# Two stages of a transformer kernel: first products placed ahead of the stage boundary

## The edit

Five moves:

- Linear attention's batch 0 gets its transposed input and its q/k projection in bank 1, and its v and natural k in bank 2; later batches stay in banks 7 and 6. TensorE issues the transposition and the q/k projection (`pe_early`) right behind stage a's transposed result, without waiting for its division.
- Phases 0, 1 and 2 of the expert layer's batch 2 go before, between and behind these: phases 0 and 1 in bank 0, phase 2 in bank 5, behind linear attention's v projection. Batch 3's phases 0, 1 and 2 stay where both stood, alone.
- ScalarE and VectorE take the matching copies at those places; both expert batches' GELU stays in one place.
- In stage a's last batch the expert outputs (phase 5) of batches 0 and 1 both stood at step 13; batch 1's goes to step 15.
- GpSimd computes linear attention's features of batch 0 before, not behind, the root of stage a's batch 3.

```diff
@@ expert phase 0
-            if m >= 2:
+            if m > 2:
                 pe.wait_ge(up["summed"], m - 1)
@@ linear attention
-    ps_v, ps_kn = c["psum"][:, 6, 0:SEQ], c["psum"][:, 6, SEQ:SEQ + P]
-    ps_qk, ps_xt = c["psum"][:, 7], c["psum"][:, 7, 0:SEQ]
+    ps_v = lambda n: c["psum"][:, 6 if n else 2, 0:SEQ]
+    ps_kn = lambda n: c["psum"][:, 6 if n else 2, SEQ:SEQ + P]
+    ps_qk = lambda n: c["psum"][:, 7 if n else 1]
+    ps_xt = lambda n: ps_qk(n)[:, 0:SEQ]
...
-    def pe_start():
-        pe.wait_ge(weights, n_weights)
-        transpose_x(0)
-        project_qk(0)
+    def pe_early(k):
+        if k == 0:
+            pe.wait_ge(weights, n_weights)
+            transpose_x(0)
+        else:
+            project_qk(0)
+
+    def pe_start(side):
         project_v(0)
+        side(0)
         pe_state(0)
+        side(1)
         transpose_x(1)
         project_qk(1)
         scores(0, 0)
@@ places in stage a's last batch, all three engines
-        in_a = dict(zip((6, 7, 8, 11, 12, 13), range(6))).get
+        in_a = dict(zip((6, 7, 8, 11, 12), range(5))).get
+        result_in_a = {13: 0, 15: 1}
@@ GpSimd
+            b["features"](0)
             a["up"]["root"](3, twice=True)
-            b["features"](0)
             f["norm"](3)
@@ ScalarE
             a["act_finish"]()
+            f["act_phase"](2, 0, bank(0))
             b["act_start"]()
             def in_b_first(s):
-                for p in ((0,), (2,), (3,))[s]:
-                    f_pair(1, p)
+                if s == 0:
+                    f["act_phase"](3, 0, f_bank[3])
+                else:
+                    f_pair(1, s + 1)
@@ VectorE
             dve.wait_ge(f["up"]["measured"], 2)
+            f["dve_phase"](2, 1, bank(0))
             b["dve_start"]()
             def in_b_first(s):
-                for p in ((1,), (4, 5))[s]:
-                    f_pair(1, p)
                 if s == 0:
+                    f["dve_phase"](3, 1, f_bank[3])
                     r["split_table"]()
+                else:
+                    for p in (4, 5):
+                        f_pair(1, p)
@@ TensorE
+            a["pe_finish"](0)
+            pe.wait_ge(a["m_done"], B * NH)
+            f["pe_phase"](2, 0, bank(0))
             pe.wait_ge(f["up"]["summed"], 2)
-            a["pe_finish"]()
-            pe.wait_ge(a["f_done"], B)
-            pe.wait_ge(a["o_done"], NG * B)
+            a["pe_finish"](1)
+            b["pe_early"](0)
+            f["pe_phase"](2, 1, bank(0))
+            b["pe_early"](1)
             pe.wait_ge(a["co_done"], B * NH // 2)
             pe.wait_ge(a["ce_done"], B * NH // 2)
-            b["pe_start"]()
+
+            def in_b_start(k):
+                if k == 0:
+                    f["pe_phase"](2, 2, bank(5))
+                else:
+                    pe.wait_ge(a["f_done"], B)
+
+            b["pe_start"](in_b_start)
             def in_b_first(s):
                 ...
-                if s < f["PHASES"]:
+                if s < 3:
+                    f["pe_phase"](3, s, f_bank[3])
+                elif s < f["PHASES"]:
                     f_pair(1, s)
```

More of the change, by code:

```diff
@@ L593, in pe_batch, with pe_finish @@
         side(NH)
-    def pe_finish():
-        values(last, NG - 1)
-        transpose_out(last)
+    def pe_finish(k):
+        if k == 0:
+            values(last, NG - 1)
+        else:
+            transpose_out(last)
     return dict(
@@ L863, in copy_xt @@
             act.wait_ge(v_ps, n - 1)
-        act.activation(xt[:, n % 2], ps_xt, ACT.Copy).then_inc(xt_sb, 1)
+        act.activation(xt[:, n % 2], ps_xt(n), ACT.Copy).then_inc(xt_sb, 1)
     def relu_qk(n):
@@ L870, in relu_qk @@
             act.wait_ge(qk_sb, 2 * n)
-        act.activation(raw[:, 0, :], ps_qk[:, 0:SEQ], ACT.Relu, bias=bqk[:, 0:1]).then_inc(raw_done, 1)
-        act.activation(raw[:, 1, :], ps_qk[:, SEQ:2 * SEQ], ACT.Relu, bias=bqk[:, 1:2]).then_inc(raw_done, 1)
+        act.activation(raw[:, 0, :], ps_qk(n)[:, 0:SEQ], ACT.Relu, bias=bqk[:, 0:1]).then_inc(raw_done, 1)
+        act.activation(raw[:, 1, :], ps_qk(n)[:, SEQ:2 * SEQ], ACT.Relu, bias=bqk[:, 1:2]).then_inc(raw_done, 1)
         act.wait_ge(raw_done, 2 * n + 1)
@@ L929, in natural @@
             dve.wait_ge(av_done, NG * (n - 1))
-        dve.tensor_tensor(va[:, u, :, :, 0:DH], ps_v.rearrange("p (t h d) -> p t h d", t=TPB, h=NH), by_head(bv[:, :]),
+        dve.tensor_tensor(va[:, u, :, :, 0:DH], ps_v(n).rearrange("p (t h d) -> p t h d", t=TPB, h=NH), by_head(bv[:, :]),
                           ALU.add).then_inc(v_sb, 1)
@@ L933, in natural @@
             dve.wait_ge(kv_ps, n)
-        dve.tensor_tensor(kn[:, :], ps_kn, bk_row[:, :], ALU.add).then_inc(kn_sum, 1)
+        dve.tensor_tensor(kn[:, :], ps_kn(n), bk_row[:, :], ALU.add).then_inc(kn_sum, 1)
         dve.wait_ge(kn_sum, n + 1)
@@ L1008, in transpose_x @@
         pe.wait_ge(xh_done, n + 1)
-        if later(n):
+        if later(n, 2):
             pe.wait_ge(raw_done, 2 * n)
         for t in range(TPB):
-            ins = pe.transpose(ps_xt[:, t * P:(t + 1) * P], xh[:, t, :], c["ident"][:, :])
+            ins = pe.transpose(ps_xt(n)[:, t * P:(t + 1) * P], xh[:, t, :], c["ident"][:, :])
         ins.then_inc(xt_ps, 1)
@@ L1016, in project_qk @@
         pe.wait_ge(xt_sb, n + 1)
-        pe.matmul(ps_qk[:, 0:SEQ], wq[:, :], xt[:, n % 2], start=True, stop=True)
-        pe.matmul(ps_qk[:, SEQ:2 * SEQ], wk[:, :], xt[:, n % 2], start=True, stop=True).then_inc(qk_ps, 1)
+        pe.matmul(ps_qk(n)[:, 0:SEQ], wq[:, :], xt[:, n % 2], start=True, stop=True)
+        pe.matmul(ps_qk(n)[:, SEQ:2 * SEQ], wk[:, :], xt[:, n % 2], start=True, stop=True).then_inc(qk_ps, 1)
     def project_v(n):
@@ L1025, in project_v @@
         for t in range(TPB):
-            pe.matmul(ps_v[:, t * P:(t + 1) * P], xt[:, n % 2, t * P:(t + 1) * P], wv[:, :], start=True, stop=True)
-        pe.matmul(ps_kn, xt[:, n % 2, 0:P], wk[:, :], start=True, stop=True).then_inc(v_ps, 1)
+            pe.matmul(ps_v(n)[:, t * P:(t + 1) * P], xt[:, n % 2, t * P:(t + 1) * P], wv[:, :], start=True, stop=True)
+        pe.matmul(ps_kn(n), xt[:, n % 2, 0:P], wk[:, :], start=True, stop=True).then_inc(v_ps, 1)
     def pe_state(n):
@@ L1154, in linear_attention_stage @@
         norm=norm, features=features, act_start=act_start, act_batch=act_batch, act_finish=act_finish, dve_start=dve_start,
-        dve_batch=dve_batch, dve_finish=dve_finish, pe_start=pe_start, pe_batch=pe_batch, pe_finish=pe_finish, f_done=f_done, m_done=m_done,
+        dve_batch=dve_batch, dve_finish=dve_finish, pe_early=pe_early, pe_start=pe_start, pe_batch=pe_batch, pe_finish=pe_finish, f_done=f_done, m_done=m_done,
         o_done=o_done, y_used=y_used, kv_sb=kv_sb, xt_sb=xt_sb, raw_done=raw_done, v_sb=v_sb, kn_sum=kn_sum)
@@ L2450, in f_phase, with f_in_a @@
                 phase(m, p, bank(m - 2) if k == 3 and p < 3 else f_bank[m])
-        in_a = dict(zip((6, 7, 8, 11, 12, 13), range(6))).get
+        in_a = dict(zip((6, 7, 8, 11, 12), range(5))).get
+        result_in_a = {13: 0, 15: 1}
+        def f_in_a(phase, s):
+            if s in result_in_a:
+                m = result_in_a[s]
+                phase(m, 5, f_bank[m])
+            elif in_a(s) is not None:
+                for m in range(2):
+                    phase(m, in_a(s), f_bank[m])
         in_r_first = {1: 3, 3: 4, 5: 5}.get
@@ L2585, in _ @@
             for n in range(B):
-                a["act_batch"](n, whole_pair(f_pair, 0, in_a) if n == last else nothing)
+                a["act_batch"](n, (lambda s: f_in_a(f["act_phase"], s)) if n == last else nothing)
             a["act_finish"]()
+            f["act_phase"](2, 0, bank(0))
             b["act_start"]()
             def in_b_first(s):
-                for p in ((0,), (2,), (3,))[s]:
-                    f_pair(1, p)
+                if s == 0:
+                    f["act_phase"](3, 0, f_bank[3])
+                else:
+                    f_pair(1, s + 1)
             def in_b_last(s):
@@ L2625, in _ @@
             for n in range(B):
-                a["dve_batch"](n, in_a_first if n == 0 else whole_pair(f_pair, 0, in_a) if n == last else nothing)
+                a["dve_batch"](n, in_a_first if n == 0 else (lambda s: f_in_a(f["dve_phase"], s)) if n == last else nothing)
             a["dve_finish"]()
             dve.wait_ge(f["up"]["measured"], 2)
+            f["dve_phase"](2, 1, bank(0))
             b["dve_start"]()
             def in_b_first(s):
-                for p in ((1,), (4, 5))[s]:
-                    f_pair(1, p)
                 if s == 0:
+                    f["dve_phase"](3, 1, f_bank[3])
                     r["split_table"]()
+                else:
+                    for p in (4, 5):
+                        f_pair(1, p)
             def in_b_last(s):
@@ L2705, in in_a_last @@
                     pe.wait_ge(a["f_done"], last)
-                if in_a(s) is not None:
-                    f_pair(0, in_a(s))
```

(18 more changed lines are left out.)

## The program it belongs to

```python
# a: softmax(q k^T / sqrt(dk) + bias) v, 16 heads of width 8, 256 positions
x = x + _L0_attn_a_ref(_layernorm(x), ...)
# f: every token takes its best expert
logits = xt @ Wg.T
top1 = jnp.argmax(logits, axis=-1)
h = gelu((xhat * s_e + b_e) @ w1 + bb1); out = h @ w2 + bb2     # kept where top1 == e
x = x + _L0_ffn_ref(_layernorm(x), ...)
# b: q, k = relu(.) + 1e-6; causal sums of k v^T
num = jnp.einsum('bhld,bhlde->bhle', q, kv)
den = jnp.maximum(jnp.einsum('bhld,bhld->bhl', q, k_cum)[..., None], DEN_EPS)
out = num / den                                                  # then out @ out_w.T + out_b
x = x + _L0_attn_b_ref(_layernorm(x), ...)
```

## The kernel as it stood

| | before |
|---|---|
| median of 3 runs | 566.3 us (563.02 to 568.46) |
| the profiled execution, its own time | 567.37 us |
| its span, slowest core (6) | 565.6 us |
| spans of the cores | 559.0 to 565.6 us; only cores 5 and 6 above 559.5 |
| mean granted TensorE clock | 0.957 on cores 5 and 6, 0.968 to 0.977 on the others |
| busy, core 6 | TensorE 491.3 us (87%), VectorE 360.5 (64%), ScalarE 326.1 (58%), GpSimd 223.0 (39%) |
| chain that ended last | TensorE 64%, VectorE 14%, ScalarE 11%, issue 6% |

### Profiler output for the unedited kernel

The page is one execution under the profiler, slowest core; times in us unless marked ns, Lnnn a source line. Parts: engine busy times, 40 slices in busy tenths (PEclk is TensorE's granted clock), DMA queues, the critical chain, the costliest instruction groups (busy, mean ns, idle before and its releaser), DMA issues.

```text
span 565.6 us, 13199 instructions; the slowest of 8 cores (559.0 to 565.6 us)
## 1 busy us (share of the span) xinstructions
PE 491.3 (87%) x4588; PEld 359.3 (64%) x4588; DVE 360.5 (64%) x1267; ACT 326.1 (58%) x905; POOL 223.0 (39%) x482
## 2 busy tenths in 40 slices
PE   2799998778889699999999997898779999998885
PEld 1467666546557577778688784566457768785562
DVE  7799897565673635647356467548575665655676
ACT  1599999433223256665767654436566676666433
POOL 5572322384340616150242004603157454545244
PEclk9699999988997879999999999999998999998899
DMA  5751200040000012420010000000000000000000
GB/s 134 190 144 51 57 3 0 2 109 2 1 2 2 28 30 58 161 57 3 23 36 1 2 3 0 2 1 1 1 1 1 2 2 0 2 2 2 1 11 27
DMA packets 22817, 16.34 MB, mean 29 GB/s; under 512 B 3664, under 2 KB 21344, under 8 KB 22752
## 3 DMA queue, kind: packets, MB, share of 16 engines
q1 hardware_dynamic: 21528, 14.92, 9.7%
q10 hardware_dynamic: 1224, 0.59, 0.4%
HBM read 8.68 MB, written 0.52 MB: 16 GB/s over the span
## 4 chain that ended last, share of the span: by engine, by line
PE 64%; DVE 14%; ACT 11%; issue 6%; POOL 2%; ACTq 1%; DMA 1%; DVEq 0%; POOLq 0%
PE banks L1591 5%; PE banks L1580 5%; PE banks L1601 4%; PE banks L2317 4%; PE banks L2347 4%; PE banks L2300 4%; PE banks L1820 3%; PE banks L535 3%; PE banks L2326 3%; PE banks L1618 3%; PE banks L2359 3%; PE banks L710 2%; PE banks L2303 2%; ACT a_prob L332 2%; DVE x_stream L1944 2%
## 5 line engine op out<-in xcount | busy, mean ns | idle before, releaser
L2080 POOL TENSOR_SCALAR r_pt<-r_pt,c_share 128x128 f32<-128x128 f32 (+1 forms) x128 | 53.0, 426 | 85.1 <-DVE c_share L2203 85.1
L1357 ACT ACTIVATE r_spread<-banks,r_nmax 128x256 f32<-128x256 f32 x128 | 52.2, 500 | 40.2 <-DVE r_nmax L1465 40.2
L1465 DVE TENSOR_REDUCE r_nmax<-banks 128x2 f32<-128x512 f32 x64 | 41.2, 685 | 39.5 <-PE banks L1591 36.7
L332 ACT ACTIVATE a_prob<-a_sc,a_nmax 128x256 f32<-128x256 f32 x128 | 55.5, 503 | 3.3 <-DVE a_nmax L421 3.2
L2114 ACT ACTIVATE r_pt<-r_pt,c_nmax 128x128 f32<-128x128 f32 (+1 forms) x128 | 56.6, 450 | 0.0
L421 DVE CUSTOM_DVE_ANT_0 a_sc<-banks,a_bias 128x256 f32<-128x256 f32 x128 | 47.9, 418 | 7.3 <-PE banks L525 6.9
L120 POOL TENSOR_SCALAR root<-moments 128x2 f32<-128x2 f32 x32 | 6.1, 192 | 111.7 <-DVE moments L153 104.8
L535 PE MATMUL banks<-ident,a_prob 128*128 128x128 f32 x256 | 39.9, 280 | 6.5 <-ACT a_prob L332 2.4
L2194 DVE CUSTOM_DVE_ANT_0 r_pt<-banks,c_mask 128x128 f32<-128x128 f32 (+1 forms) x128 | 37.0, 353 | 11.0 <-PE banks L2317 10.2
L1591 PEld LDWEIGHTS banks<-r_table,r_stack 128*32 128x32 bf16 x1024 | 33.7, 205 | 10.6 <-issue 10.6
L1591 PE MATMUL banks<-r_table,r_stack 128*32 128x256 bf16 x1024 | 40.1, 295 | 0.0
(11 more groups left out here) (269 smaller groups left out, 1152.1 us busy)
## 6 DMA issues: line engine op xcount, KB each, us to landing
r_stack<-r_parts SPq DMA_DIRECT2D x45, 64.0 KB
a_stack<-a_parts SPq DMA_DIRECT2D x42, 64.0 KB
a_bias<-in_a_bias SPq DMA_DIRECT2D x3, 768.0 KB, 6.7
a_bias<-in_a_bias SPq DMA_DIRECT2D x2, 384.0 KB, 5.4
x_stream<-in_x SPq DMA_DIRECT2D x4, 128.0 KB, 2.8
g_w<-in_g_w SPq DMA_DIRECT2D x1, 512.0 KB, 4.8
c_wq<-in_c_wq SPq DMA_DIRECT2D x1, 512.0 KB, 4.7
c_wk<-in_c_wk SPq DMA_DIRECT2D x1, 512.0 KB, 5.5
```

What stands on the lines that cost most here:

```text
L332: ins = act.activation(prob[:, at, qt, :], sc[:, at, qt, :], ACT.Exp, bias=nmax[:, at, qt:qt + 1], scale=-1.0)
L1357: ins = act.activation(prob[:, s % 4, i, :], ps_s[:, s % 4, i * SEQ:(i + 1) * SEQ], ACT.Exp, bias=nmax[:, s % 4, i:i + 1], scale=-1.0)
L2080: ins = pool.tensor_scalar(prob[:, at, span], prob[:, at, span], 0.0, share[:, at, t:t + 1], ALU.add, ALU.mult)
```

## Expected

No engine is full from 107 to 125 us; a chain hopping between TensorE, VectorE and ScalarE bounds it. Savings of 1.3 + 0.9 + 1.9 - 0.2 = 3.9 us take 566.3 to 562.4 us, range 558.2 to 566.6.

## Timing with the edit

Slower: a run takes 2.5% more time than it did.

| | before | changed, first timing | changed, again | changed, again |
|---|---|---|---|---|
| slowest core, median us | 564.98 (4 executions) | 579.03 (4) | 562.91 (4) | 561.92 (10) |
| ratio to the kernel before timed with it (95% interval) | | 1.0246 (1.0185 to 1.0308) | 0.9948 (0.9929 to 0.9967) | 0.9935 (0.9912 to 0.9958) |
| executions in which some cores had a mean clock of 0.92 | 0 of 4 | 4 of 4 | 1 of 4 | 0 of 10 |

The time that the forecast is held against is the first: 579.03 us, 2.5% slower. The ratios leave out an execution in which one die (cores 0 to 3 or 4 to 7) was disturbed by a lower clock and the other not, but in two of the first four both dies were hit alike, with two cores each, and those two make the 1.0246.

What follows compares the result with a forecast made beforehand.

Steps and rivals of the forecast that it cites:

- I see nothing later that would take it back: Behind the boundary: no later stage would undo the 3.9 us gain, as the chain of the rest is mostly TensorE.
- The strongest way to the other side: Products moved up cost more than they free, for instance by the clock falling earlier or again later: about 567 to 570 us.
- The copy of the probability tile no longer waits for the second expert update: 1.3 us: Last but one probability tile's copy, at 108.40 us, goes ahead of expert batch 1's update, moved to step 15: about 1.3 us.
- Linear attention no longer waits for the division: 0.9 us, together 2.1 us at the first masks: Linear attention's first transposition loses its 0.91 us idle; with the earlier copy, first scores and masks come about 2.1 us sooner.
- One hidden product leaves the chain: 1.9 us, less 0.2 for its transposition and logits: One of two expert hidden products moves into TensorE's 1.16 us wait for natural k: 1.9 us saved, at most 0.2 lost.
- The sum: 3.9 us, to 562.4 us: Whole kernel: 1.3 + 0.9 + 1.9 - 0.2 = 3.9 us saved, taking 566.3 to 562.4 us.
- Up to 3.4 us more if the clock stayed up at the boundary: If the fuller boundary also keeps TensorE's clock up from 120 to 134 us, up to 3.4 us more are gained.

## Looking back

### Why the prediction was wrong on the time and mostly right on the work

**The main cause of the measured outcome is a granted TensorE clock of 0.81 on two to four cores for about 160 us of causal attention, more than 200 us behind the boundary that the change touches.** In the profiled execution four cores had it from 364 to 524 us and ended at 575.8 to 577.2 us; the other four ended at 554.9 to 556.9 us. The metric is the slowest core, so 579.03 us were measured. The change alone does not bring it: the same changed kernel took 562.91 us (median of 4 executions, one with the lower clock) and 561.92 us (10 executions, none) when timed again; and the kernel before, timed beside these, had a lower clock in 9 of 36 executions and took up to 623.45 us in them (which stretch was slow there was not traced). When causal attention's first projections were computed twice, it came in 5 of 5 executions. Why it came in all of the first four executions of the changed kernel, and in none of the four of the kernel before, is not explained.

The step of the prediction that failed is "I see nothing later that would take it back". It treated the stages behind the change as fixed, although a stretch of lower clock of 160 us can fall into them. The strongest way to the other side had the right kind of cause, a clock that falls again later on, but priced it from a fall of the boundary's own size, at 567 to 570 us; the level that came lasted 160 us and cost 20 us. The range of 558.2 to 566.6 us had no room for it. It did hold both later timings, 562.91 and 561.92 us.

Term by term, at the boundary, where no trace has that level. Medians of a trace's eight cores, in us from the start; the last column is the median end of cores without the lower clock, over all executions:

| | first mask starts | staying hidden products end | last expert update of the boundary starts | cores end |
|---|---|---|---|---|
| before | 121.50 | 129.29 | 139.82 | 560.1 |
| output of expert batch 1 at step 15 alone | 120.52 | 128.69 | 138.90 | 558.5 |
| and linear attention early | 118.56 | 127.72 | 138.26 | 558.1 |
| the whole change | 118.56 | 126.23 | 136.84 | 557.0 |

Each row is one traced execution; two further traces of the changed kernel lie up to 0.7 us below the last row. The medians also mix cores whose clock fell at different places: five of eight cores of the kernel before had 0.79 from 112 to 120 us, none of the changed kernel had. Cores that agree in the clock size the terms better: 1.00 from 92 to 120 us and 0.72 from 120 to 132 us, as on cores 5 and 6 of the kernel before and on five cores in two later traces of the changed kernel. First core 6 before, then one of the five:

```profile
120.05 4.81 DVE L950 TENSOR_TENSOR b_am<-banks,b_causal 128x1024 f32<-128x1024 f32 x4 [2.58 <-PE banks L1051]
125.08 3.75 PE L710 MATMUL banks<-f_xt,f_w1s 128*128 128x256 f32 x8 [0.39 <-DVE f_logit L771]
```

```profile
117.95 2.36 DVE L954 TENSOR_TENSOR b_am<-banks,b_causal 128x1024 f32<-128x1024 f32 x2 [2.58 <-PE banks L1055]
121.00 2.36 DVE L954 TENSOR_TENSOR b_am<-banks,b_causal 128x1024 f32<-128x1024 f32 x2 [0.70 <-PE banks L1055]
123.58 2.05 PE L712 MATMUL banks<-f_xt,f_w1s 128*128 128x256 f32 x4 [0.70 <-DVE f_logit L773]
```

- *The copy of the probability tile no longer waits for the second expert update: 1.3 us.* Right: on these cores the copy starts at 106.82 to 107.15 us instead of 108.24 and 108.40, 1.3 us sooner, and stage a's division 1.1 us sooner. With this move alone, the division and the masks came 0.9 us sooner and the kernel's cores ended 1.6 us sooner; what made the rest of the 1.6 is not shown.
- *Linear attention no longer waits for the division: 0.9 us, together 2.1 us at the first masks.* Right: from the copy to the first masks it was 11.65 us and is 10.79, and the masks start at 117.61 to 117.95 us instead of 119.90 and 120.05, 2.1 us sooner. (1.3 and 0.9 add up to 2.2; the prediction rounded.) The 2.9 us of the medians in the table are this and the clock. So is, in part, the fall of the medians' lead to 1.6 us at the hidden products when linear attention was early and the expert products stood at their old place: three of the five cores of the kernel before with 0.79 ahead of the masks had 0.88 to 1.00 from 120 to 134 us, while the cores of that run had 0.75 to 0.88. At the end the early start added 0.4 us, which is not clear of noise (-0.2 to 1.6).
- *One hidden product leaves the chain: 1.9 us, less 0.2 for its transposition and logits.* This is the over-sized term: on these cores the time from the first mask to the end of the staying hidden products fell from 8.78 to 7.7 us, by 1.1 us and not 1.7. The products themselves took nearly what was forecast (0.94 us at the full clock for the moved one, measured 1.10; 1.87 us at the lower level for the one that stayed, measured 2.04). But what stayed starts 5.6 us behind the first mask instead of 5.0. GpSimd's row of roots, normalisations and features runs without a pause from 108 us and delivers the last expert input only at 120.0 us; TensorE waits 1.57 us for it, with scores queued behind, and VectorE 0.7 us between two masks. The forecast looked only at GpSimd's first result.
- *The sum: 3.9 us, to 562.4 us.* On these cores 3.2 us were left at the hidden products (2.1 and 1.1) and 3.3 at the last expert update (135.88 to 136.22 us against 139.37 and 139.51). Undisturbed cores of all executions gained 560.1 - 557.0 = 3.1 us (2.6 to 3.7), so the gain stayed to the end, and the kernel took 562.91 and 561.92 us, 2.8 and 4.0 us under the kernel before timed with it. That this comes within 0.5 us of 562.4 is in part luck: the forecast started from 566.3 us, the kernel before timed beside took 565.7 and 565.9.
- *Up to 3.4 us more if the clock stayed up at the boundary.* It did not: in the first profile of the changed kernel the clock was at half for 6.8 us between 121 and 131 us on all eight cores.

Moving the last expert transposition behind linear attention's scores, to get back the 0.7 us that VectorE idles between its masks, made the cores 0.9 us slower: VectorE then waited for that batch's logits instead (0.88 us).

### What to carry to other kernels

Look at every core's span and granted clock before explaining a slower time: here cores of one program ended 20 us apart, the slow ones with a mean clock of 0.92 and the others with 0.97 to 0.98, and the first four executions all fell on one side. When work is moved into gaps, follow every engine's row to its last delivery in the stretch, not to the first one needed; here part of the gain ended at GpSimd, busy without a pause. And compare cores whose clock fell at the same places: medians of eight cores showed 2.9 us at the first masks, cores with the same clock the 2.1 us that the change gave.

### What the runs showed of the hardware

- TensorE's granted clock has a level of 0.81 beside half and full. In the two traces that hold it, it lay on two or four cores, neighbours in pairs (0, 1, 6 and 7; 2 and 3), and the other cores kept a mean of 0.98 to 1.00 in that stretch. It began at 363.8 to 364.3 us, in a row of back to back float32 products, and lasted 159.6 to 161.5 us (worked out from the granted clock of stretches of 1 us). Where the Trainium skill, "TensorE: Matmul & The Clock Gate", Part 1, speaks of the whole die, these traces decide: two cores of a die had it and two had not. By the mean clocks of untraced executions, a lower clock on all four cores of a die occurs as well, in one of the first four of the changed kernel and in seven of the nine of the kernel before.
- It cost about 20 us a core with one such stretch. Some executions of the kernel before were up to 60 us longer: in one, cores 0 and 1 took 620.5 and 621.6 us with a mean clock of 0.794 and 0.801, while core 4 took 560.6 us. No trace was taken of those, so where their clock was low, and whether at 0.81, is not known.
- With 12 projection pieces computed twice in one place (8.4 us more on a core without the lower clock) the lower clock came in 5 of 5 executions, on a chip where it came beside them in 0 of 10 of the changed kernel and in 6 of 18 of the kernel before.
